# Capping the loads under way at the start of an eight-core graph and mixture-of-experts kernel

## The chip, the cores and the metric

The kernel runs on all eight cores of one Trainium2 chip, as one launch. Each core owns 512 of the 4096 rows. The metric is device time in microseconds of the slowest core. Cores 0 to 3 are one die, cores 4 to 7 the other.

## The reference, cut to what matters

```python
# _layernorm(x): mean 0, variance 1 over the last axis, eps 1e-5
def gnn(cur, incidence_m):                  # cur 4096x256, incidence_m = adj 4096x4096
    head = (incidence_m > 0).astype(f32)
    head = head / max(sqrt(sum(head * head, -1)), 1e-12)
    inc = incidence_m + head
    return (inc @ cur) / sum(inc, -1)
x = x + gnn(layernorm(x), adj)
# then a soft mixture of 8 experts (gate softmax minus a sigmoid threshold), 256x256 each
x = x + ffn(layernorm(x))
```

## The kernel before, in words

Each core needs all of x, normalised, and its own 512 columns of the turned adjacency. Its rows are four groups of 128. All products are made in parts: a float32 operand is split in a high part (`xn_hi`, `adj_hi`) and the rest (`xn_lo`, `adj_lo`), and a third operand, `mask`, is 1 where the adjacency is positive.

The first stage covers the 4096 inner rows in eleven steps, for groups 0 and 1 together. A step k has one chunk of x (called x0 to x10 here, `x_landing(k)`) and one piece of the adjacency (a0 to a10, `arrived(k)`). Steps 0 to 5 have two blocks of 128 rows each, so x and adjacency are 256 KB each; steps 6 to 10 have four blocks, 512 KB each. After it come eight late pieces of 512 KB (`adj_late`, groups 2 and 3) with the expert part of the kernel interleaved.

Every engine has its own hand-written order, walked by ticks (`FIRST_TICK` on), and engines meet in semaphores alone:

- SP issues every load. `load_x(k)` (line 392) and `load_adj(s)` (line 385) wait only where the landing ring is full: x's ring holds 16 blocks, so x7 must wait until two pairs of blocks were used (`xn_lo_ready`, line 395), x8 until four. In the loop at lines 398 to 404 the order is x0, a0, x1, x2, a1, x3, a2, x4, a3, x5, a4, x6, a5, x7, a6, x8, a7, then small loads, and so on.
- VectorE (DVE), in the loop at lines 928 to 943: statistics of x0 (line 682), then for each k: `masks(k)` (line 694), `low(k)` (line 701), for k = 0 also statistics of x1 and `low_x(0)` (line 687), then statistics of x(k+2), then `low_x(k)`. So the statistics of x2 stand ahead of everything that step 1 needs of DVE, and those of x7 ahead of `low_x(5)`.
- GpSimd (POOL) turns statistics into the inverse deviation `rstd` (lines 458 and 460).
- ScalarE (ACT): `high(0)` (line 521), then for each k `scale_x(k)` (line 530 scales, line 532 makes `xn_hi`) and `high(k+1)`. So ACT takes a1 ahead of scaling x1, and a6 behind x5.
- TensorE (PE): 18 warm-up products (line 1102), then per step and block five products for each of two groups (lines 994 to 999). A pair of blocks waits for `xn_lo_ready`, a step for `adj_lo_ready` and `mask_ready`.

Of the kernel before, what the change touches and what calls it, by code (L numbers as in the profile page):

```python
# [18 lines left out]
D = 256  # L19
# [28 lines left out]
ROW_PAIR = 2  # L48
# [6 lines left out]
X_CHUNKS = len(STEPS)  # L55
# [6 lines left out]
UNIT = SHARED * P  # L62
# [3 lines left out]
def place(s, units):  # L66
    first = FIRST_UNIT[s] % units
    assert first * UNIT + SIZE[s] <= units * UNIT
    return slice(first * UNIT, first * UNIT + SIZE[s])


def steps_to_free(s, units):

    return min(n for n in range(s + 1) if FIRST_UNIT[n] >= FIRST_UNIT[s + 1] - units)
# [49 lines left out]
SPREAD_AT = 19  # L124
TICKS = 100
OTHERS_AFTER = 7
W_FROM = 2
WARM_UP = 18


def build_program():
    nc = bass.Bass("TRN2", target_bir_lowering=False)

    x_all = nc.dram_tensor("x_all", [N * D], F32, kind="ExternalInput").ap()
    x_own = nc.dram_tensor("x_own", [P, G, D], F32, kind="ExternalInput").ap()
    adj_shared = nc.dram_tensor("adj_shared", [N * UNIT], F32, kind="ExternalInput").ap()
# [7 lines left out]
    with ExitStack() as ctx:  # L144
# [3 lines left out]
        def sem(name):  # L148
            return ctx.enter_context(nc.semaphore(name))
# [87 lines left out]
        x_landed = [sem(f"x_landed{k}") for k in range(X_CHUNKS)]  # L237
        adj_landed = [sem(f"adj_landed{s}") for s in range(len(STEPS))]
# [86 lines left out]
        def arrived(s):  # L325
            return adj_in[:, place(s, ADJ_RING)]
# [4 lines left out]
        def x_place(k):  # L331
            first, blocks, _ = STEPS[k]
            return slice(first % X_RING * D, (first % X_RING + blocks) * D)

        def pairs_to_free(end):

            return max(0, -(-(end - X_RING) // ROW_PAIR))
# [8 lines left out]
        def x_landing(k):  # L346
            return x_in[:, x_place(k)].rearrange("p (c e) -> p c e", e=D * ROW_PAIR)

        def one_piece(t, k, width):

            first, blocks, _ = STEPS[k]
            return t[first * P * width:(first + blocks) * P * width].rearrange("(p e) -> p e", p=P)
# [12 lines left out]
        def last_step(b):  # L365
            return max(s for s, (_, _, groups) in enumerate(STEPS) if groups[0] in BATCHES[b])

        def combined_by(n):

            alternate = len(BATCHES[0]) * PAIRS  # L370
            return PAIR * (n // SHARED * SHARED + SHARED if n < alternate else n + 1)

        def w_place(k):

            return x_in[:, k * STEP:(k + 1) * STEP]
# [6 lines left out]

        @block.sync
        def _(sp):
            def load_adj(s, source):
                over = steps_to_free(s, ADJ_RING)
                if over:
                    sp.wait_ge(adj_lo_ready, over)
                    sp.wait_ge(mask_ready, over)
                sp.dma_start(arrived(s), source).then_inc(adj_landed[s], 16)  # L390

            def load_x(k):
                over = pairs_to_free(FIRST_UNIT[k + 1])
                if over:
                    sp.wait_ge(xn_lo_ready, over)
                sp.dma_start(x_landing(k), one_piece(x_all, k, D).rearrange("p (c e) -> p c e", e=D * ROW_PAIR)).then_inc(x_landed[k], 16)

            load_x(0)
            for k in range(X_CHUNKS):
                if 0 < k < X_CHUNKS - 1:  # L400
                    load_x(k + 1)
                load_adj(k, one_piece(adj_shared, k, UNIT))
                if k == 0:
                    load_x(1)
                if k == OTHERS_AFTER:
                    sp.wait_ge(b_zeroed, 1)
                    for row in (0, B_LOW):
                        sp.dma_start(b_in[row:row + PAIRS, :], b_exp).then_inc(b_landed, 16)
                    sp.wait_ge(bias_zeroed, 1)
                    for row in PART_ROWS:  # L410
                        sp.dma_start(bias_in[row:row + E, :], b_exp.rearrange("q (i d) -> (q i) d", i=PAIR)
                                     ).then_inc(bias_landed, 16)
                    sp.wait_ge(gate_zeroed, 1)
                    sp.dma_start(gate_raw[:, :, 0:NG], gate).then_inc(gate_landed, 16)
                    sp.dma_start(gate_bias[:, :], gate_b.to_broadcast([P, NG])).then_inc(gate_b_landed, 16)
            sp.dma_start(x1[:, :, :], x_own).then_inc(own_landed, 16)

            for i in range(LATE):
                load_adj(X_CHUNKS + i, adj_late[i])
                if W_FROM <= i < W_FROM + W_QUARTERS:  # L420
                    q = i - W_FROM

                    sp.wait_ge(xn_lo_ready, pairs_to_free(J + (q + 1) * STEP // D))
                    sp.dma_start(w_place(q), w_exp[q]).then_inc(w_landed[q], 16)
            for g in range(G):

                if g < SHARED:
                    sp.wait_ge(combined, combined_by(EXPERTS.index((g, PAIRS - 1))))
                elif g < G - 1:
                    sp.wait_ge(finished, g - SHARED + 1)  # L430
                else:
                    sp.wait_ge(combined, PAIR * len(EXPERTS))
                sp.dma_start(out[:, g, :], x1[:, g, :]).then_inc(stored, 16)
            sp.wait_ge(stored, 16 * G)
# [552 lines left out]
        def _(pe):  # L987
# [117 lines left out]
            for t in range(FIRST_TICK, TICKS):  # L1105
                if t < 0:
                    s = t - FIRST_TICK
                    first, blocks, groups = STEPS[s]
                    wait_step(s)
                    for b in range(blocks):  # L1110
                        if b % ROW_PAIR == 0:
                            pe.wait_ge(xn_lo_ready, (first + b) // ROW_PAIR + 1)
                        for i, g in enumerate(groups):
                            tile(s, first + b, b * len(groups) + i, g)
                elif t < TILES:
                    s = X_CHUNKS + t // LATE_BLOCKS
                    first, _, (g,) = STEPS[s]
                    n = t % LATE_BLOCKS
                    if n == 0:
                        wait_step(s)  # L1120
                    tile(s, first + n, n, g)
# [55 lines left out]
```

## Time and profile before

| what | us |
|---|---|
| median of three runs (lowest, highest) | 117.02 (115.95, 117.13) |
| the profiled execution, whole | 117.15 |
| its span on the slowest core (core 3) | 115.6 |
| spans of the eight cores | 112.4 to 115.6 |
| PE busy on core 3 | 104.4 (90%) |
| DVE busy | 89.5 (77%) |
| ACT busy | 61.5 (53%) |
| POOL busy | 33.3 (29%) |

The span runs from the first to the last instruction of a core; the profiled execution's whole time is 1.55 us longer. All times inside the trace are counted from the start of the span of the core in question, which is core 3 where no other is named.

### The profile page before, as it was taken

How to read it: one execution, taken by the hardware profiler on the slowest of the kernel's cores; microseconds unless marked ns; L12 is line 12 of the kernel's file. 1: busy time of each engine (PE TensorE's matmuls, PEld its weight loads, DVE VectorE, ACT ScalarE, POOL GpSimd, SP SyncE). 2: the span in 40 equal slices, each digit the busy share in tenths (PEclk: the TensorE clock that was granted, in tenths of full speed). 3: DMA queues.
4: the chain of work that ended last, by engine and by line, in shares of the span. 5: the costliest groups of instructions: out<-in, count | busy, mean ns of one | idle time of the engine just before them, and what ended most of it. 6: DMA issues, size and time to landing. Idle time of an engine off the chain costs nothing.

```text
span 115.6 us, 2451 instructions; the slowest of 8 cores (112.4 to 115.6 us)
## 1 busy us (share of the span) xinstructions
PE 104.4 (90%) x767; PEld 95.1 (82%) x767; DVE 89.5 (77%) x171; ACT 61.5 (53%) x122; POOL 33.3 (29%) x54
## 2 busy tenths in 40 slices
PE   3969699696999999999979799999999999999980
PEld 1328799686999999999979699989898899888870
DVE  1468999698999576298799799689999891677882
ACT  4257999189999999793999502531440011101100
POOL 6345564247136058309042500005300200010000
PEclk9999999999999999999999999999999999999998
DMA  1999997738499999999500000000000002000101
GB/s 26 250 232 247 349 303 274 276 89 332 145 252 346 300 262 333 333 333 363 234 30 0 6 3 0 0 3 6 0 0 0 0 0 96 3 0 0 45 0 45
DMA packets 6109, 15.94 MB, mean 138 GB/s; under 512 B 1072, under 2 KB 1608, under 8 KB 6096
## 3 DMA queue, kind: packets, MB, share of 16 engines
q1 hardware_dynamic: 6096, 15.79, 44.2%
q8 instruction: 6, 0.10, 0.4%
q14 instruction: 7, 0.06, 0.2%
HBM read 15.26 MB, written 0.52 MB: 137 GB/s over the span
## 4 chain that ended last, share of the span: by engine, by line
PE 34%; ACT 20%; DMA 17%; issue 11%; POOL 7%; DVE 7%; ACTq 1%; DVEq 0%; SPq 0%; POOLq 0%
PE bank L1073 15%; DMA adj_in<-adj_shared 8%; ACT x_in L530 8%; DMA adj_in<-adj_late 6%; PE bank L994 5%; ACT adj_hi L521 5%; PE bank L996 5%; PE bank L995 5%; ACT xn_hi L532 4%; DMA x_in<-x_all 3%; POOL b_parts L467 2%; POOL agg_sum L481 1%; PE bank L998 1%; PE bank L999 1%; DVE stats L682 1%
## 5 line engine op out<-in xcount | busy, mean ns | idle before, releaser
L994 PE MATMUL bank<-xn_hi,adj_hi 128*128 128x258 f32 x128 | 37.0, 289 | 4.3 <-DVE xn_lo L687 4.3
L996 PE MATMUL bank<-xn_hi,adj_lo 128*128 128x258 f32 x128 | 36.1, 282 | 0.0
L995 PE MATMUL bank<-xn_lo,adj_hi 128*128 128x256 f32 x128 | 36.0, 281 | 0.0
L994 PEld LDWEIGHTS bank<-xn_hi,adj_hi 128*128 128x128 f32 x128 | 24.1, 189 | 5.6 <-issue 5.3
L998 PE MATMUL bank<-xn_hi,mask 128*128 128x258 f32 x96 | 27.1, 282 | 0.0
L999 PE MATMUL bank<-xn_lo,mask 128*128 128x256 f32 x96 | 27.0, 281 | 0.0
L995 PEld LDWEIGHTS bank<-xn_lo,adj_hi 128*128 128x128 f32 x128 | 24.2, 189 | 0.3
L996 PEld LDWEIGHTS bank<-xn_hi,adj_lo 128*128 128x128 f32 x128 | 24.2, 189 | 0.0
L521 ACT ACTIVATE adj_hi<-adj_in 128x1024 fp32r<-128x1024 f32 (+1 forms) x19 | 17.4, 918 | 11.4 <-DMA adj_in<-adj_shared 5.6
L701 DVE TENSOR_TENSOR adj_lo<-adj_in,adj_hi 128x1024 fp32r<-128x1024 f32 (+1 forms) x19 | 20.0, 1052 | 3.4 <-ACT adj_hi L521 3.4
L999 PEld LDWEIGHTS bank<-xn_lo,mask 128*128 128x128 f32 x96 | 18.1, 189 | 0.0
L998 PEld LDWEIGHTS bank<-xn_hi,mask 128*128 128x128 f32 x96 | 18.1, 188 | 0.0
L530 ACT ACTIVATE x_in<-x_in,rstd 128x256 f32<-128x256 f32 x32 | 15.1, 525 | 0.8 <-POOL rstd L460 0.8
L687 DVE TENSOR_TENSOR xn_lo<-x_in,xn_hi 128x512 fp32r<-128x512 f32 x16 | 11.0, 690 | 4.3 <-ACT xn_hi L532 4.3
L682 DVE BATCH_NORM_STATS2 stats<-x_in 128x6 f32<-128x512 f32 x16 | 10.5, 683 | 4.0 <-DMA x_in<-x_all 4.0
L1073 PE MATMUL bank<-w_lo,x_hi 128*128 128x512 f32 (+1 forms) x34 | 13.0, 382 | 0.0
L1073 PE MATMUL bank<-w_hi,x_lo 128*128 128x512 f32 (+1 forms) x34 | 13.0, 382 | 0.0
L1073 PE MATMUL bank<-w_hi,x_hi 128*128 128x512 f32 (+1 forms) x34 | 13.0, 381 | 0.0
L460 POOL TENSOR_TENSOR rstd<-rstd,minus_half 128x2 f32<-128x2 f32 (+1 forms) x11 | 11.2, 1022 | 2.0 <-POOL rstd L458 0.5
L532 ACT ACTIVATE xn_hi<-x_in 128x512 fp32r<-128x512 f32 x16 | 10.9, 678 | 1.8 <-ACT x_in L530 0.4
L486 POOL TENSOR_SCALAR count_least<-count 128x1 f32<-128x1 f32 (+1 forms) x3 | 3.4, 1148 | 20.7 <-ACT count L578 18.5
L694 DVE TENSOR_SCALAR mask<-adj_in 128x1024 fp32r<-128x1024 f32 (+1 forms) x15 | 9.2, 614 | 0.0
(98 smaller groups left out, 133.4 us busy)
## 6 DMA issues: line engine op xcount, KB each, us to landing
adj_in<-adj_late SPq DMA_DIRECT2D x8, 512.0 KB, 11.9
x_in<-x_all SPq DMA_DIRECT2D x5, 512.0 KB, 7.1
adj_in<-adj_shared SPq DMA_DIRECT2D x5, 512.0 KB, 8.4
x_in<-w_exp SPq DMA_DIRECT2D x4, 512.0 KB, 13.1
x_in<-x_all SPq DMA_DIRECT2D x6, 256.0 KB, 6.0
adj_in<-adj_shared SPq DMA_DIRECT2D x6, 256.0 KB, 7.5
x<-x_own SPq DMA_DIRECT2D x1, 512.0 KB, 10.7
out<-x SPq DMA_DIRECT2D x4, 128.0 KB, 2.2
```

The costliest lines, as they stand in the source:

```text
L460: nc.gpsimd.tensor_tensor(rstd0[:, b], rstd0[:, b], minus_half[:, b], ALU.pow).then_inc(dev0_step, 1)
L521: nc.scalar.activation(in_ring(adj_hi, s), arrived(s), ACT.Copy).then_inc(adj_hi_ready, 1)
L530: nc.scalar.activation(part, part, ACT.Copy, scale=rstd0[:, j:j + 1]).then_inc(x_scaled, 1)
L532: nc.scalar.activation(x_rows(xn_hi, c), x_pair(c), ACT.Copy).then_inc(xn_hi_ready, 1)
L682: nc.vector.bn_stats(pair, x_landing(k)[:, c - row_pairs_of(k).start, :]).then_inc(stats0_done, 1)
L701: nc.vector.tensor_tensor(in_ring(adj_lo, s), arrived(s), in_ring(adj_hi, s).bitcast(F32), ALU.subtract).then_inc(adj_lo_ready, 1)
L994: nc.tensor.matmul(agg[g][:, 0:DX], a_hi, x_hi, start=start, stop=False)
L995: nc.tensor.matmul(agg[g][:, 0:D], a_hi, x_lo, start=False, stop=False)
L996: mm = nc.tensor.matmul(agg[g][:, 0:DX], a_lo, x_hi, start=False, stop=stop)
L998: nc.tensor.matmul(agg_m[g][:, 0:DX], m, x_hi, start=start, stop=False)
L999: mm = nc.tensor.matmul(agg_m[g][:, 0:D], m, x_lo, start=False, stop=stop)
L1073: mm = nc.tensor.matmul(o, a[:, g % SHARED, h * P:(h + 1) * P], w[:, h, at], start=(i == 0 and not with_bias), stop=(i == len(parts) - 1))
```

## The change

The first fourteen loads go through a helper `load`. From the fifth of them on, SP waits before each issue until the load issued four places earlier has landed. The fifteenth and later loads are issued as before. The order also changes at one place: a1 is issued ahead of x2. The order of the first fourteen becomes x0, a0, x1, a1, x2, x3, a2, x4, a3, x5, a4, x6, a5, x7; a6 is the fifteenth.

```diff
+IN_FLIGHT = 4
+FIRST_LOADS = 14
...
         def _(sp):
+            under_way = []
+
+            def load(to, source, landed):
+
+                if IN_FLIGHT <= len(under_way) < FIRST_LOADS:
+                    sp.wait_ge(under_way[-IN_FLIGHT], 16)
+                sp.dma_start(to, source).then_inc(landed, 16)
+                under_way.append(landed)
+
             def load_adj(s, source):
...
-                sp.dma_start(arrived(s), source).then_inc(adj_landed[s], 16)
+                load(arrived(s), source, adj_landed[s])
...
             def load_x(k):
...
-                sp.dma_start(x_landing(k), one_piece(x_all, k, D).rearrange("p (c e) -> p c e", e=D * ROW_PAIR)).then_inc(x_landed[k], 16)
+                load(x_landing(k), one_piece(x_all, k, D).rearrange("p (c e) -> p c e", e=D * ROW_PAIR), x_landed[k])
 
             load_x(0)
-            for k in range(X_CHUNKS):
-                if 0 < k < X_CHUNKS - 1:
+            load_adj(0, one_piece(adj_shared, 0, UNIT))
+            load_x(1)
+            for k in range(1, X_CHUNKS):
+                if k > 1 and k + 1 < X_CHUNKS:
                     load_x(k + 1)
                 load_adj(k, one_piece(adj_shared, k, UNIT))
-                if k == 0:
-                    load_x(1)
+                if k == 1:
+                    load_x(2)
```

## Rows read from the trace of the kernel before

**Rows 1.** Waits of PE on core 3: us in total, times, longest

```profile
PE bank L994 <- DVE xn_lo L687: 4.3, 4, 1.2
...
PE bank L1021 <- DVE inv_diag L734: 0.9, 1, 0.9
```

**Rows 2.** Waits of PE on core 4, whose span is 112.4 us

```profile
PE bank L994 <- DVE xn_lo L687: 2.6, 3, 1.1
```

**Rows 3.** Timeline of PE, 8 to 28 us: start, us; idle before it in brackets

```profile
8.87 0.36 PE L994 MATMUL bank<-xn_hi,adj_hi 128*128 128x258 f32 x1 [1.10 <-DVE xn_lo L687]
...
12.44 0.36 PE L994 MATMUL bank<-xn_hi,adj_hi 128*128 128x258 f32 x1 [0.92 <-DVE xn_lo L687]
...
23.21 0.36 PE L994 MATMUL bank<-xn_hi,adj_hi 128*128 128x258 f32 x1 [1.02 <-DVE xn_lo L687]
...
27.08 0.36 PE L994 MATMUL bank<-xn_hi,adj_hi 128*128 128x258 f32 x1 [1.25 <-DVE xn_lo L687]
```

**Rows 4.** Timeline of ACT, 9 to 11 and 22 to 25 us

```profile
9.25 0.64 ACT L521 ACTIVATE adj_hi<-adj_in 128x512 fp32r<-128x512 f32 x1 [1.32 <-DMA adj_in<-adj_shared]
9.79 0.95 ACT L530 ACTIVATE x_in<-x_in,rstd 128x256 f32<-128x256 f32 x2
10.82 0.67 ACT L532 ACTIVATE xn_hi<-x_in 128x512 fp32r<-128x512 f32 x1
...
22.68 1.06 ACT L521 ACTIVATE adj_hi<-adj_in 128x1024 fp32r<-128x1024 f32 x1 [2.59 <-DMA adj_in<-adj_shared]
```

**Rows 5.** Timeline of DVE, 8 to 13 us

```profile
8.64 0.69 DVE L682 BATCH_NORM_STATS2 stats<-x_in 128x6 f32<-128x512 f32 x1
9.26 0.43 DVE L694 TENSOR_SCALAR mask<-adj_in 128x512 fp32r<-128x512 f32 x1
9.99 0.69 DVE L701 TENSOR_TENSOR adj_lo<-adj_in,adj_hi 128x512 fp32r<-128x512 f32 x1 [0.29 <-ACT adj_hi L521]
...
11.60 0.69 DVE L687 TENSOR_TENSOR xn_lo<-x_in,xn_hi 128x512 fp32r<-128x512 f32 x1 [0.32 <-ACT xn_hi L532]
```

**Rows 6.** Timeline of POOL: the inverse deviation of x1

```profile
8.03 1.24 POOL L460 TENSOR_TENSOR rstd<-rstd,minus_half 128x2 f32<-128x2 f32 x1
```

**Rows 7.** Timeline of SP's queue: issues of x1 with x2, a1, x5, x7, a6

```profile
1.98 0.89 SPq L396 DMA_DIRECT2D x_in<-x_all  x2
2.91 0.43 SPq L390 DMA_DIRECT2D adj_in<-adj_shared  x1
...
5.62 0.54 SPq L396 DMA_DIRECT2D x_in<-x_all  x1
...
12.38 0.33 SPq L396 DMA_DIRECT2D x_in<-x_all  x1
12.75 0.43 SPq L390 DMA_DIRECT2D adj_in<-adj_shared  x1
```

**Rows 8.** Line 396, one issue each, in order: x0, x1, x2, x5, x7

```profile
DMA to landing us min/median/max: 3.0/3.0/3.0
DMA to landing us min/median/max: 4.8/4.8/4.8
DMA to landing us min/median/max: 5.5/5.5/5.5
DMA to landing us min/median/max: 8.0/8.0/8.0
DMA to landing us min/median/max: 8.7/8.7/8.7
```

**Rows 9.** Line 390, one issue each, in order: a1, a6

```profile
DMA to landing us min/median/max: 6.3/6.3/6.3
DMA to landing us min/median/max: 9.8/9.8/9.8
```

**Rows 10.** DMA, 0 to 10 us in 40 slices of 0.25 us

```profile
GB/s 0 0 0 0 0 0 0 0 33 115 90 197 385 393 401 393 230 320 131 0 0 115 352 205 107 172 279 320 254 156 156 262 221 328 385 401 369 393 246 328
```

**Rows 11.** DMA, 10 to 20 us: packets and mean rate

```profile
DMA packets 1122, 2.88 MB, mean 288 GB/s; under 512 B 122, under 2 KB 122, under 8 KB 1122
```

## The prediction

> **What bounds the kernel now.** I read the cores first: they spread from 112.4 to 115.6 us, and core 3 sets the time. Then the waits of PE. PE is busy for 90% of the span, so time is to be had only where it stands still. On core 3 it waits four times for `xn_lo`, 4.3 us in all [rows 1]; on core 4 three times, 2.6 us [rows 2]. The 0.9 us at line 1021 [rows 1] lies at the end of a round trip that starts with PE's own products and moves with them. The timeline of PE places the four: ahead of step 0 (1.10 us), step 1 (0.92), step 5 (1.02) and step 6 (1.25) [rows 3]. All the change does lies in front of these four.
>
> Behind each of them I followed the chain back through DVE, ACT and POOL to a landing. A landing is an issue plus its time to landing. x0 lands 3.0 us after its issue [rows 8], and step 0 hangs on x0 alone. x1 is issued at 1.98 and lands after 4.8, at 6.8; x2, the second issue of the same row, at 1.98 + 0.45 = 2.43, lands at 7.9; a1 at 2.91 + 6.3 = 9.2 [rows 7 to 9]. x5 lands at 5.62 + 8.0 = 13.6, x7 at 12.38 + 8.7 = 21.1, a6 at 12.75 + 9.8 = 22.55 [rows 7 to 9].
>
> Step 1: ACT stood idle 1.32 us until a1 was there, made `adj_hi` at 9.25 and scaled x1 at 9.79 [rows 4]. The inverse deviation of x1 was ready at 8.03 + 1.24 = 9.27 [rows 6]. So a1 cost ACT 9.79 - 9.3 = about 0.5 us there, and `low_x(1)` followed `xn_hi` at 11.60 [rows 5]. Step 6: ACT stood idle 2.59 us until a6 landed [rows 4], and 27.08 is 4.5 us of splitting and scaling behind that landing.
>
> **The change, part by part.**
>
> *a1 ahead of x2.* The landings before came in the order of issue, about 1 us apart (6.8, 7.9, 9.2), so I let the two swap places: a1 at 7.9, x2 at about 9.2. ACT then makes `adj_hi` of step 1 behind its own work, before 9.27, and scales x1 at about 9.3 instead of 9.79: 0.5 us saved on ACT. But DVE walks its list in order, and the statistics of x2 stand ahead of mask, `adj_lo`, the statistics of x3 and `low_x(1)`. They ran at 8.64 [rows 5]; now they wait for x2, to 9.25. From there 0.69 + 0.43 + 0.69 + 0.69 = 2.5 us of work [rows 5] (the statistics of x3 are taken as long as those of x2), less some 0.3 of overlap between neighbours (8.64 to 9.26 is 0.62 for 0.69), puts `low_x(1)` at 11.4 to 11.5 against 11.60. So DVE takes back all but 0.1 to 0.2 us of ACT's gain. The bounds: x2 a further 0.5 us late would make this -0.3 (a loss); x2 as early as before would make it 0.5 (ACT's part whole). I take 0.2.
>
> On core 3 even this does not reach the end: step 6 waits for a6, and ACT had 2.59 us of idle time in front of it, so only a6's landing counts there. On a core like core 4, which waits 1.7 us less [rows 1, 2], the 0.2 may be kept.
>
> *The cap.* Ten issues (x2 to x7 in the new order) now wait for the load four places before. Behind SP's wait stand only later loads; no other engine waits for SP but through landings. What it costs depends on whether the DMA engines run dry. Before, from 10 to 20 us, they moved 288 GB/s [rows 11]. Four loads of 262 KB are 1.05 MB, 3.64 us at that rate. A load with nothing ahead of it was there 3.0 us after its issue [rows 8]. With 0.1 us for SP to notice, the loop closes in 3.1 us, below 3.64: four under way can carry 1.05 MB / 3.1 us = 338 GB/s, 17% more than was moved. The engines should stay fed, and a load issued later stands in a shorter queue and lands at the same time. I cost the cap at 0.
>
> x7 is issued when x5 has landed, at 13.6, rather than at 12.38; a6 follows, about 1.2 us later than before. In front of it a4, x6 and a5 are then still under way, 1.05 MB or 3.6 us. That hides a 1.2 us delay. If that cover were gone, x7 and a6 would land up to 1.2 us later and steps 5 and 6 of core 3 with them.
>
> *Sum.* 117.15 for the profiled execution, less 0.2, is 116.95. The median of the three runs is 0.13 below the profiled execution, so 116.8. The bounds of the cap are those of the rivals: -1.1 to +2.9 us. Between them I take 0, since the row nearest to a capped load, x0's, closes the loop in time.
>
> **Rivals.**
>
> *Shorter queues end the hole (faster).* The 0.25 us slices show a hole: from 4.5 to 6.5 us the rates are 131, 0, 0, 115, 352, 205, 107, 172, a mean of 135 GB/s [rows 10]. Against 288 that is 2 us x 153 GB/s = 0.31 MB, or 1.06 us. It falls where several loads stand in the queue, x1, x2 and a1 among them [rows 7 to 9]. If it comes from that, the cap ends it: x1 and all behind it land 1.1 us sooner, a6 at 21.5, step 6 at 26.0, and the time is about 116.0; two holes of that size gone would bring 115.0. Against it: from 8 to 10 us a1 and x5 were still under way, with 221 to 401 GB/s in the slices, and the hole starts on x1's own load, which the cap doesn't touch. The Trainium skill (DMA: Bandwidth & Descriptors, section on latency and other measured facts) speaks for it: it gives HBM access as 0.2 us on average and 2 us at high load, and says that a lighter load makes the fixed cost smaller. No row here separates that from chance.
>
> *Four are too few (slower).* The loop's time under load may be that of x1, 4.8 us with two loads ahead of it [rows 8], not x0's 3.0. Then four loads give 1.05 MB / 4.8 us = 218 GB/s. The 2.62 MB behind the first four and ahead of x7 (eight loads of 262 KB and x6 of 524 KB) need 12.0 us instead of 9.1, and x7 and a6 land 2.9 us later: steps 5 and 6 start 2.9 us later, 119.9 us. Halfway, at 250 GB/s, it is 1.4 us and 118.4. It decides as soon as a load with three others under way takes over 3.64 us for its round. For it: x1's row. Against it: x1's time holds its share of the hole, without which it is 3.7. The Trainium skill (the same page, section on rules for kernel authors) speaks for this rival: issue a DMA early and wait late, so that its fixed setup cost lies beside other work; the change issues late.
>
> *x2 holds up DVE (slightly slower).* If x2, now behind a1 and behind a wait for x0, lands at 10.2 instead of 9.2, statistics, mask, `adj_lo` and `low_x(1)` all slide by 1 us, and so does step 1: 117.8 on a core like core 4, nothing on core 3.
>
> *The cap does nothing,* since loads are served in turn anyway: this is my forecast but for the 0.2.
>
> **How the numbers follow.** About 1% (1.2 us) is what a measurement of this kernel can tell from no change. Chances: the forecast 0.50 (almost all within 1%: 0.46, 0.03 faster, 0.01 slower), the hole 0.27 (116.0 to 115.0: 0.19 faster, 0.08 within), four too few 0.17 (0.16 slower, 0.01 within), x2 holds up DVE 0.06 (0.03 slower, 0.03 within). That makes 0.22 faster, 0.58 within, 0.20 slower. The range goes from 115.4, most of the way to two holes gone, to 118.4, the halfway case of too few.
>
> **What would show it.** Right: DMA from 10 to 20 us still near 288 GB/s; x7 and a6 landing within 0.5 us of before though issued 1.2 us later; ACT's idle time ahead of `adj_hi` of step 1 gone, DVE idle for x2 in its place; step 1's wait 0.7 to 0.9 us. The hole: rates of 250 and more from 4.5 to 6.5 us, and step 1's wait near 0. Too few: zeros between landings in the DMA slices, SP waiting for landings while the rate falls, longer waits ahead of steps 5 and 6. Wrong altogether: a time outside the range, or a change that comes from behind step 6.

## The result, and the profile after

The change makes the kernel slower: ratio of times 1.0175, 95% interval 1.0131 to 1.022. The medians of five runs each are 118.32 us (117.66 to 118.62) and 116.72 us. Ratios here and below compare the fast runs of each kernel alone, as some executions of every kernel fall in a slower state. The profiled execution took 118.32 us, its slowest core is now core 0 with 116.8 us.

The waits of PE on that core answer to [rows 1]; the columns are us in total, times, longest:

```profile
PE bank L1007 <- DVE xn_lo L700: 5.1, 4, 2.6
```

The same list for SP's own queue shows the waits that the cap added (line 392), 8.4 us in ten waits:

```profile
SPq L392 <- DMA x_in<-x_all: 5.4, 6, 2.1
...
SPq L392 <- DMA adj_in<-adj_shared: 3.0, 4, 1.1
```

The timeline of PE answers to [rows 3]: steps 0, 1, 5 and 6.

```profile
8.63 0.36 PE L1007 MATMUL bank<-xn_hi,adj_hi 128*128 128x258 f32 x1 [0.71 <-DVE xn_lo L700]
...
12.13 0.36 PE L1007 MATMUL bank<-xn_hi,adj_hi 128*128 128x258 f32 x1 [0.86 <-DVE xn_lo L700]
...
23.60 0.36 PE L1007 MATMUL bank<-xn_hi,adj_hi 128*128 128x258 f32 x1 [1.02 <-DVE xn_lo L700]
...
28.77 0.35 PE L1007 MATMUL bank<-xn_hi,adj_hi 128*128 128x258 f32 x1 [2.55 <-DVE xn_lo L700]
```

Step 1 starts 0.3 us sooner than on core 3 before, step 6 1.7 us later: 28.77 against 27.08, with 2.55 us of waiting against 1.25. Core 0 itself had started step 6 at 25.78 before:

```profile
25.78 0.36 PE L994 MATMUL bank<-xn_hi,adj_hi 128*128 128x258 f32 x1 [0.91 <-DVE xn_lo L687]
```

Core 3 was late before and core 0 is late now. In the mean of the eight cores step 6 starts at 27.2 us instead of 25.9, 1.3 us later, and the span grew by 1.5 us (113.9 to 115.4). The timeline of DVE on core 0 says for what PE waits there:

```profile
8.79 0.69 DVE L695 BATCH_NORM_STATS2 stats<-x_in 128x6 f32<-128x512 f32 x1 [0.30 <-DMA x_in<-x_all]
...
11.29 0.69 DVE L700 TENSOR_TENSOR xn_lo<-x_in,xn_hi 128x512 fp32r<-128x512 f32 x1 [0.28 <-ACT xn_hi L545]
...
26.74 1.29 DVE L695 BATCH_NORM_STATS2 stats<-x_in 128x6 f32<-128x512 f32 x2 [0.51 <-DMA x_in<-x_all]
27.94 1.28 DVE L700 TENSOR_TENSOR xn_lo<-x_in,xn_hi 128x512 fp32r<-128x512 f32 x2
```

The first two lines are the part that went as forecast: DVE now waits 0.30 us for x2, and `low_x(1)` comes at 11.29 instead of 11.60 [rows 5]. The last two are the loss on core 0. Step 6 needs `low_x(6)`; in DVE's list the statistics of x8 stand ahead of it, and x8 was late. Its issue and landing, with those of x7 and a6 (timeline of SP's queue, then line 393, one issue each: x7, a6, x8):

```profile
14.86 0.33 SPq L393 DMA_DIRECT2D x_in<-x_all  x1
15.23 0.42 SPq L393 DMA_DIRECT2D adj_in<-adj_shared  x1
17.16 0.33 SPq L393 DMA_DIRECT2D x_in<-x_all  x1
```

```profile
DMA to landing us min/median/max: 6.6/6.6/6.6
DMA to landing us min/median/max: 8.4/8.4/8.4
DMA to landing us min/median/max: 9.5/9.5/9.5
```

x7 lands at 21.5, a6 at 23.6 and x8 at 26.7. x8 isn't capped itself; it stands behind what the cap delayed. Only core 0 is held by x8. On the other seven cores DVE never waits for it; on six of them (cores 1 to 6) ACT stands idle until a6 lands, as here on core 1:

```profile
23.19 1.06 ACT L534 ACTIVATE adj_hi<-adj_in 128x1024 fp32r<-128x1024 f32 x1 [1.85 <-DMA adj_in<-adj_shared]
```

In the middle of the eight cores (issue plus time to landing on each) a6 went from 20.2 to 22.4 us. The reason is the rate. From 10 to 17 us, in 40 slices, core 0 of the changed kernel shows the busy share of its DMA engines in tenths, and the bytes:

```profile
DMA  8559595679654589969444676854566997555553
...
DMA packets 752, 1.63 MB, mean 233 GB/s; under 512 B 83, under 2 KB 83, under 8 KB 752
```

The same for core 0 of the kernel before:

```profile
DMA  9999979768689999999979999857989998999999
...
DMA packets 952, 2.21 MB, mean 315 GB/s; under 512 B 105, under 2 KB 105, under 8 KB 952
```

Nines before, fours to seven for long stretches after: the DMA engines stand partly idle while loads of the stage are still to come. The zeros between landings that I had named as the sign of too few loads don't appear in this window on core 0, where the lowest slice is 94 GB/s. The mean of the eight cores is 310 GB/s before (297 to 319) and 232 after (192 to 265).

A second trace of the late step 6 is in the granted clock. Windows of core 0 (busy time of each engine, then PEclk, DMA share, GB/s):

```profile
28.00:30.00 2.00, 1.24 (x10) 1.27 (x11) 2.00 (x5) 2.00 (x4) 1.67 (x2) 0.96 0.62 238
30.00:32.00 2.00, 2.00 (x11) 2.00 (x11) 2.00 (x3) 1.82 (x5) 0.09 (x1) 0.50 0.66 182
32.00:34.00 2.00, 2.00 (x14) 2.00 (x14) 2.00 (x5) 2.00 (x4) 1.18 (x2) 0.68 0.97 274
```

PE had waited 2.55 us, started, and about a microsecond later was granted 0.50, the 1.2 GHz level, until some 33 us. Core 4's clock fell to that level too, after a wait of 1.82 us; those of cores 1 and 7 did not, after 1.76 and 1.54 us. Whether that costs at the end was one of the questions below.

### The profile page after: what moved, and what is told of

Read it like the earlier page. It is cut to its first block, busy times and chain, and to the rows that moved or that the text cites. A ratio compares the mean times of both kernels' runs of the same rounds, so it can differ in the third digit from the quotient of the medians.

```text
span 116.8 us, 2461 instructions; the slowest of 8 cores (114.6 to 116.8 us)
## 1 busy us (share of the span) xinstructions
PE 106.2 (91%) x767; PEld 96.8 (83%) x767; DVE 89.6 (77%) x171; ACT 61.6 (53%) x122; POOL 31.8 (27%) x54
## 4 chain that ended last, share of the span: by engine, by line
PE 67%; DMA 19%; DVE 5%; issue 4%; ACT 2%; DVEq 0%; ACTq 0%; SPq 0%
DMA x_in<-x_all 15%; PE bank L1086 14%; PE bank L1007 11%; PE bank L1009 11%; PE bank L1008 11%; PE bank L1011 8%; PE bank L1012 8%; DMA adj_in<-adj_shared 4%; DVE xn_lo L700 1%; DVE odd_sums L919 1%; DVE x L938 1%; ACT x_in L543 1%; PE bank L1083 1%; PE bank L1042 1%; PE bank L1074 1%
## 5 line engine op out<-in xcount | busy, mean ns | idle before, releaser
L1007 PE MATMUL bank<-xn_hi,adj_hi 128*128 128x258 f32 x128 | 37.6, 294 | 5.3 <-DVE xn_lo L700 5.1
L1007 PEld LDWEIGHTS bank<-xn_hi,adj_hi 128*128 128x128 f32 x128 | 24.6, 192 | 7.0 <-issue 6.7
L1011 PE MATMUL bank<-xn_hi,mask 128*128 128x258 f32 x96 | 27.6, 287 | 0.0
L1012 PEld LDWEIGHTS bank<-xn_lo,mask 128*128 128x128 f32 x96 | 18.7, 194 | 0.0
L471 POOL TENSOR_SCALAR rstd<-stats 128x2 f32<-128x2 f32 (+1 forms) x11 | 4.4, 397 | 17.4 <-DVE stats L695 17.4
```

Of the source, the lines that this page charges most:

```text
L1007: nc.tensor.matmul(agg[g][:, 0:DX], a_hi, x_hi, start=start, stop=False)
L1011: nc.tensor.matmul(agg_m[g][:, 0:DX], m, x_hi, start=start, stop=False)
L1012: mm = nc.tensor.matmul(agg_m[g][:, 0:D], m, x_lo, start=False, stop=stop)
```

## The experiments

All edits are to the changed kernel. Runs of different groups were made on different chips, whose times for the kernel before differ by 1%, so ratios to the kernel before on the same chip are compared, not times. The rate is the mean of the eight cores from 10 to 17 us; it isn't quite like for like, as in a late stream that window holds more of the 256 KB loads and fewer of the 512 KB ones.

| kernel | ratio to before (95%) | GB/s, 10 to 17 us (cores) |
|---|---|---|
| before | 1 | 310 (297 to 319) |
| changed: loads 5 to 14 wait, four under way | 1.0175 (1.0131 to 1.022) | 232 (192 to 265) |
| order only | 1.0003 (0.9971 to 1.0036) | 314 (286 to 324) |
| cap only, old order | 1.0173 (1.0132 to 1.0214) | 241 (227 to 271) |
| six under way | 1.004 (1.0001 to 1.008) | 292 (264 to 306) |
| three under way | 1.0371 (1.0308 to 1.0433) | 210 (180 to 242) |
| one under way | 141.0 us, one run | 108 (95 to 112) |
| loads 5 and 6 wait | 1.0012 (0.9964 to 1.006) | 314 (301 to 330) |
| loads 5 to 7 wait | 1.0082 (1.0033 to 1.0131) | 275 (260 to 304) |
| loads 5 to 8 wait | 1.0119 (1.0056 to 1.0181) | 244 (214 to 269) |
| loads 9 to 14 wait | 1.0167 (1.0116 to 1.0217) | 225 (210 to 245) |

**Order or cap.** Three theories: the cap starves the queue (S); the order costs, as DVE waits for x2 (O); each wait costs, however many loads are under way (W).

```diff
-IN_FLIGHT = 4
+IN_FLIGHT = 14
```

> The new order with the cap taken away (14 under way). In the changed kernel x4 took 4.57 us from its issue on core 0 (8.11 to 12.68), so four loads of 262 KB carry 1.05 MB / 4.57 us = 229 GB/s, less than the 288 GB/s of before. Theory S (starved queue: the cap costs, the order gains a little): 116.3 us, ratio to before 0.990 to 1.000, a6 landing near 20.2 us in the middle of the cores. Theory O (the order costs, since DVE's list waits for x2): 118.2 us, ratio 1.01 to 1.02.

The order alone is worth nothing that can be measured, 1.0003. The same view as above on core 0:

```profile
DMA  8999997999799989999999896879899899997768
...
DMA packets 900, 2.16 MB, mean 308 GB/s; under 512 B 99, under 2 KB 99, under 8 KB 900
```

The cap alone, in the old order, has the whole loss:

```diff
             load_x(0)
-            load_adj(0, one_piece(adj_shared, 0, UNIT))
-            load_x(1)
-            for k in range(1, X_CHUNKS):
-                if k > 1 and k + 1 < X_CHUNKS:
+            for k in range(X_CHUNKS):
+                if 0 < k < X_CHUNKS - 1:
                     load_x(k + 1)
                 load_adj(k, one_piece(adj_shared, k, UNIT))
-                if k == 1:
-                    load_x(2)
+                if k == 0:
+                    load_x(1)
```

> The cap of four with the old order (x2 ahead of a1). Theory S: as slow as the change or 0.2 us slower, 118.3 to 118.6 us, a6 landing near 22.4 us in the middle of the cores. Theory O: back to the time of before, 116.7 us.

1.0173: theory O is out.

**How many under way.** `IN_FLIGHT = 6`, `3` and `1` in the new order.

> New order, six under way. Theory S: six loads of 262 KB in a loop of 4.57 us would carry 344 GB/s, over the 288 that were moved, so the cap no longer binds: 116.3 to 116.9 us. Theory W (each wait of SP for a landing costs, however many loads are under way, as SP issues late): between, 117.3 us or more. Theory O: 118.2 us.

> New order, three under way. Theory S: three loads in a loop of 4.0 to 4.57 us carry 172 to 197 GB/s against 229; the 2.6 MB ahead of x7 take 13.3 to 15.2 us in place of 11.5, and the end comes 1.8 to 3.7 us later than with four: 120.1 to 122.0 us. Theories O and W: near the changed kernel, 118.3 us to 118.8 us.

> New order, one load under way at a time: how long a load alone takes in the middle of the stage. Theory B (a load alone takes what x0 took, 3.0 us; what lengthens the loop is sharing): 2.8 to 3.2 us from issue to landing for the 256 KB loads, 262 KB / 3.1 us = 85 GB/s, and a time of some 135 to 140 us. Theory L (loads in the middle of the stage are slow in themselves, since the other cores load too): 4 us and more for each, 145 us or more.

Six: 1.004, little of the loss left; three: 1.0371, and 120.46 us in the median, inside what S expected. W, by which six would have taken 117.3 us or more, is out (116.50 us). One under way took 141.0 us and shows what a load takes by itself in the middle of the stage. Line 393 on core 0, four issues in turn (a0, x1, a1 and x2 with x3 in one row) and the DMA slices from 2 to 12 us, 0.25 us each:

```profile
DMA to landing us min/median/max: 2.6/2.6/2.6
DMA to landing us min/median/max: 2.6/2.6/2.6
DMA to landing us min/median/max: 2.5/2.5/2.5
DMA to landing us min/median/max: 2.7/2.7/2.7
```

```profile
GB/s 82 115 172 393 238 49 0 0 0 0 0 90 131 287 361 172 8 0 0 0 0 0 82 172 229 393 172 0 0 0 0 0 131 238 156 344 172 8 0 0
```

2.6 us for 262 KB, and for about half of that time nothing moves. Both the load and the whole time lie just outside theory B's figures (2.8 us, 140 us), on opposite sides, and far from theory L's 4 us. So a load in the middle of the stage isn't slow in itself; sharing makes it slow. What it shares with isn't shown: the cap binds on all eight cores at once, so with one under way the other cores load less too. Theory L's figure is out, but no run separates a core's own loads from those of the others. The time from issue to landing of a4, in the middle of the eight cores, is 2.6 us with one under way, 4.1 with three, 5.4 with four, 5.6 with six and 8.2 without a cap, while the rate climbs 108, 210, 232, 292, 310. Already with three under way each load takes longer than alone, and the rate rises all the same; from four to six the time hardly grows.

**Is the clock a second cost?** Six more of the warm-up products ahead of step 6:

```diff
+FILL_AT = 6
+FILL = 6
...
                     first, blocks, groups = STEPS[s]
+                    if s == FILL_AT:
+                        for _ in range(FILL):
+                            nc.tensor.matmul(turned, idle_in[:, 0:P], idle_in[:, 0:PAIR * D], start=True, stop=True)
                     wait_step(s)
```

> The changed kernel with six more of the warm-up products on PE ahead of step 6 (they write a bank that is not in use yet), about 1.3 us of work in a wait that was 0.9 to 2.6 us. In the changed kernel cores 0 and 4 waited 2.55 and 1.82 us there, and after it the granted clock was 0.50 from 30 to 32 us (core 0); their mean clock is 0.985, and core 0 was the slowest core. Theory C (the long wait costs a second time, through the clock): no core near 0.985 any more, and the slowest core 0.4 to 0.9 us sooner: 117.4 to 117.9 us. Theory N (what the clock takes is given back by the later wait at the spread product, which was gone on core 0): the clock is whole and the time stays at 118.2 us.

The clock was whole (two rows of the cores' list, spans and mean granted clock), and the ratio stayed: 1.0186 (1.0131 to 1.024), against 1.0175.

```profile
core 0: 116.0 us, clock 0.998
core 1: 116.9 us, clock 1.000
```

So no gain from a whole clock can be measured, though intervals of half a per cent to either side leave room for a small one; theory N stands. The fillers themselves delayed nothing: on every core step 6 starts 0.8 us after the start of `low_x(6)`, with and without them. In the changed kernel the two cores whose clock fell, 0 and 4, waited 0 and 0.2 us at the spread product, the other six 1.0 to 1.1 us (core 0 before: 1.1 us). That fits theory N: part of what the clock took was given back there.

**Which loads' waits.** `FIRST_LOADS = 8`, and the reverse:

```diff
+FREE_LOADS = 8
...
-                if IN_FLIGHT <= len(under_way) < FIRST_LOADS:
+                if FREE_LOADS <= len(under_way) < FIRST_LOADS:
```

> The cap of four on the fifth to the eighth load alone (x2, x3, a2, x4); from a3 on SP issues as before. Theory S with the loss where the rate fell (9.5 to 17 us in the changed kernel): a6 lands near 20.2 us again and the time is 116.2 to 116.8 us. If the early waits cost (theory E): 117.4 to 118.3 us.

> The first eight loads issue freely, the ninth to the fourteenth (a3, x5, a4, x6, a5, x7) wait for the load four places ahead. Theory S with the loss where the rate fell: as slow as the change, 117.7 to 118.3 us, a6 landing near 22 us. Theory E: 116.2 to 116.8 us.

Both cost: 1.0119 and 1.0167, which together is more than the whole cap costs, so neither theory holds for both. My expectation for the first was wrong. The rate was 244 GB/s in the mean from 10 to 17 us although SP had issued everything up to a5 by 11.6 us. To exclude the chip, the first went on one chip with the kernel before:

> The kernel before once more, for its trace on the chip of the two runs beside it. If the low rates that followed the short cap (loads 5 to 8) from 9.5 to 17 us belong to that chip, they show here too: under 250 GB/s. If they belong to the cap: near 300 GB/s from 10 to 17 us, a6 near 20 us in the middle of the cores.

> The cap on loads 5 to 8 again, beside the kernel before. If the cap's loss outlasts the cap: 230 to 250 GB/s from 10 to 17 us although nine loads stand in the queue from about 11.5 us on, a6 near 22 us. If that was the chip or chance: near 300 GB/s, a6 near 20.5 us.

316 GB/s (305 to 340) for the kernel before, 244 (201 to 272) beside it (120.18 us, one run): it is the cap. The loss outlasts the waits, but not to 17 us. In the mean of the eight cores the short cap moved 194 GB/s from 10 to 13 us, 267 from 13 to 16 and 324 from 16 to 18; the kernel before moved 310, 317 and 304. Then the cap on fewer loads, `FIRST_LOADS = 6` and `7`:

> The cap on the fifth and sixth load alone (x2 waits for x0, x3 for a0); a2 and all behind it are issued freely from about 5.3 us on, x4 some 3 us ahead of the changed kernel. Theory S (only too few loads under way costs): the queue is short for a moment around 4.5 us alone, where every trace has its hole anyway: 1.000 of before, 0.996 to 1.004. Theory E (any wait in the early issues costs): 1.008 or more.

> The cap on the fifth to seventh load: x2 waits for x0, x3 for a0, a2 for x1; x4 and all behind it issue freely. The two early waits alone cost nothing (1.001), those with a2's and x4's cost 1.012. If the wait of x4 for a1 is what empties the queue: 1.000 to 1.004 and 290 GB/s or more from 10 to 17 us. If the wait of a2 for x1, across the hole at 5 us, is enough: 1.008 to 1.013 and some 240 GB/s.

Two waits (x2 for x0, x3 for a0) cost nothing that can be measured, 1.0012. With a2 for x1 added it is 1.0082 and 275 GB/s, between the two rates expected; with x4 for a1 as well 1.0119 and 244. The estimates grow wait by wait, and the wait of a2 is enough for a loss clear of 1; but the intervals of neighbours overlap, so what each single wait adds isn't shown.

**Does the loss outlast the wait?** No cap, one drain:

```diff
+DRAIN_AHEAD_OF = 8
...
-                if IN_FLIGHT <= len(under_way) < FIRST_LOADS:
-                    sp.wait_ge(under_way[-IN_FLIGHT], 16)
+                if len(under_way) == DRAIN_AHEAD_OF:
+                    sp.wait_ge(under_way[-1], 16)
```

> No cap; once, ahead of the ninth load (a3), SP waits until the eighth (x4) has landed, so that the queue runs empty once, near 11 us; then all issue freely. Theory H (after a queue has run short, the rate stays low for some 6 us however many loads are queued): 230 to 260 GB/s from 13 to 18 us. Theory Q (only the empty time itself is lost, some 2 us): 300 GB/s or more from 13 to 18 us. Either way the time is near 118.5 us.

It took 119.75 us in its one run, against 117.36 us in the median for the kernel before on that chip. Core 3, the slowest, 10 to 20 us in slices of 0.25 us, and SP's issues around the drain (a3, x5 and those behind):

```profile
GB/s 402 393 254 25 8 0 0 0 0 0 49 82 82 319 393 262 311 410 410 336 197 16 33 49 0 66 221 311 320 311 279 238 311 107 156 254 262 344 336 385
```

```profile
11.53 0.33 SPq L392 DMA_DIRECT2D adj_in<-adj_shared  x1
11.90 0.43 SPq L392 DMA_DIRECT2D x_in<-x_all  x1
...
14.26 0.44 SPq L392 DMA_DIRECT2D adj_in<-adj_shared  x1
```

Next to nothing moves from 11 to 12.5 us, as meant. The rate then comes back to 262 to 410 GB/s from 13.25 to 15 us, and falls again to 0 to 66 from 15.25 to 16.5 us, with seven loads issued since 11.53, of which two had landed by 15.7. From 13 to 18 us the cores moved 177 to 247 GB/s, 212 in the mean, under what theory H expected; the kernel before moved 284 to 338 there in its two traces. Q, by which only the empty time is lost, is out; H has the direction, not the course, as the rate rose before it fell.

**A version meant to beat both.** In the run of the order only the wait ahead of step 6 is 0.90 to 0.92 us on seven cores (1.08 on the other) and on those seven has nothing to do with a landing: DVE takes the statistics of x8 ahead of `low_x(6)`. The order only, with this:

```diff
+LOW_FIRST = 5
...
+                    if k >= LOW_FIRST:
+                        low_x(k)
                     if k + 2 < X_CHUNKS:
                         statistics_x(k + 2)
-                    if k > 0:
+                    if 0 < k < LOW_FIRST:
                         low_x(k)
```

> A version that may beat both: the new order without the cap, and on VectorE from k = 5 on low_x(k) ahead of the statistics of x(k+2). Every uncapped run shows a wait of about 0.91 us ahead of step 6, in which PE waits for low_x(6) while VectorE takes the statistics of x8 (two of 0.69 us). If that wait sets the end, it goes and the ratio to before is 0.990 to 0.995 (0.6 to 1.1 us); if VectorE or ACT is then late somewhere else (the statistics of x8 to x10 come later), 0.997 to 1.003.

0.994 (0.9894 to 0.9985), so 0.6% faster than the kernel before by this ratio. It is not a secure gain: the medians of the twelve and of the 23 runs beside it are 117.30 and 117.36 us. On core 0 `low_x(6)` ran at 23.74, as soon as `adj_lo` was done, and the statistics behind it:

```profile
22.49 1.21 DVE L715 TENSOR_TENSOR adj_lo<-adj_in,adj_hi 128x1024 fp32r<-128x1024 f32 x1
23.74 0.69 DVE L701 TENSOR_TENSOR xn_lo<-x_in,xn_hi 128x512 fp32r<-128x512 f32 x1
```

With the order only it had run at 24.82, behind the statistics at 23.63. PE's wait ahead of step 6 is gone on four cores. On the other four 0.24 to 1.15 us are left; there ACT stood idle for 0.8 to 1.8 us until a6 landed, so on these cores it is the load again.

## Why the prediction was wrong

The forecast was no change, 116.8 us; it is 1.75% slower, 118.32 us, by the rival "four are too few", near its halfway case of 118.4 us. I had given that rival a chance of 0.17. The time lies just inside my range only because the range ends at that halfway case; the forecast itself had no loss in it.

- *Where PE waits, and on what:* right. Nearly all of the loss, 1.3 of 1.5 us in the mean of the cores, lies ahead of step 6 and runs through landings to a6 and, on core 0, to x8, which I had not priced: behind the capped loads in the queue, ahead of `low_x(6)` in DVE's list.
- *a1 ahead of x2, worth 0.2 us:* the mechanism was right in the trace (`low_x(1)` at 11.29, DVE waiting for x2), its worth at the end was not measurable (1.0003).
- *The cap, costed at 0:* this step failed. I took 3.0 us, the landing of x0, for the loop, and 1.05 MB / 3.1 us = 338 GB/s for what four can carry, and held that only a loop over 3.64 us would cost. Measured, one load alone takes 2.6 us, even less, but with four under way a load takes 5.4 us (a4), and the engines moved 232 GB/s. (Once x6 is one of the four they are 1.31 MB, and 1.31 MB / 5.4 us = 243 GB/s.) The mistake was to carry a time measured with an empty queue over to a shared one: with more loads under way each took longer, and the rate rose all the same. So there was no single loop time to set against 3.64 us.
- *x7's cover of 3.6 us:* gone with it. The 1.05 MB ahead of x7 were no cover at 232 GB/s, as they were late themselves: a6 landed at 22.4 us in the middle of the cores, 2.2 us later than before.
- *The nearest row was there:* x1's 4.8 us with two loads ahead of it [rows 8]. It gave 218 GB/s; 232 was measured. I had put it down to the hole.
- *The hole (faster rival):* refuted. It is in every trace with three or more loads under way, with or without the cap, and a drained queue makes a new one.
- *The Trainium skill's two sentences* (DMA: Bandwidth & Descriptors) went opposite ways. The section on latency and other measured facts says that a lighter load on HBM makes the fixed cost smaller. The time of a4 did fall here, from 8.2 to 5.4 us, but it holds the time behind other loads, so no run shows the fixed cost by itself; the kernel became slower. The section on rules for kernel authors says to issue a DMA early and to wait for it late. The runs agree in the direction: issuing later cost from the third capped load on (1.0082, then 1.0119 and 1.0175), while the first two waits cost nothing that can be measured (1.0012).

## What to carry to other kernels

A loop time taken from the first load of an empty queue is too short to price a cap: take it from a load that had others ahead of it, or don't cap. Here six loads under way cost 0.4%, four 1.75% and three 3.7%, and a single drain cost some 2% in its one run. And when a wait is nearly the same on every core (0.91 us ahead of step 6), look first for an order in an engine's list: turning two entries round took that wait away on four of eight cores, though what it gave at the end, 0.6% by the ratio, isn't secure.

## What the runs showed of the hardware

When the queue had run empty and was filled again, the rate came back for about 2 us and then fell for over a microsecond with loads queued: to 0 to 66 GB/s from 15.25 to 16.5 us, 3.7 us after the issue at 11.53. The hole at the kernel's start has the same place: it begins at 4.5 us [rows 10], 3.4 us after the issue of x0 at 1.07. Why a refilled queue falls back is not settled; nor whether the capped runs lose their rate by many small holes of this kind or by waiting for the slowest of the engines that share a load. No run tells the two apart.

The granted clock fell to 0.50 a microsecond after PE had resumed from a wait of 2.55 us on core 0. Core 4's fell after 1.82 us; it did not fall after 1.76 us on core 1, nor after the waits of about 1 us. Six filler products in that wait kept it whole, without a gain at the end.
